# Graph network with five edge passes: the second pass turns its denominators back with eight-column matmuls

## The diff under test

In the second pass the denominators are no longer transposed. Each of their four 128x128 blocks is multiplied by the eight columns 0, 16, ..., 112 of the identity, which picks one row of each head, and the 4 x 8 results lie side by side in the PSUM bank. ScalarE then reads 32 contiguous columns in place of every sixteenth of 512. The numerators and the other passes are as before.

```diff
+        head_columns = w("ident").rearrange("p (h x) -> p h x", h=HEADS1)[:, :, 0]
...
-                back = [num[:, s, :]] + ([den[:, s, :]] if kind != "sum" else [])
+                back = [num[:, s, :]] + ([den[:, s, :]] if kind in ("soft", "gat") else [])
                 mm = transposes(OUT_BANK[kind], back)
+                if kind == "attn":
+                    for j in range(CH):
+                        mm = pe.matmul(bank(OUT_BANK[kind] + 1)[:, j * HEADS1:(j + 1) * HEADS1],
+                                       den[:, s, j * P:(j + 1) * P], head_columns, start=True, stop=True)
                 mm.then_inc(SEM[e, "turned"], 1)
...
-                    small = bank(b + 1).rearrange("p (c h x) -> p c h x", c=CH, h=h)[:, :, :, 0]
+                    small = bank(b + 1).rearrange("p (c h x) -> p c h x", c=CH, h=h)[:, :, :, 0] if (
+                        kind != "attn") else bank(b + 1, CH * h).rearrange("p (c h) -> p c h", c=CH)
                     nc.scalar.activation(rows_out[:, s, :, D:D + h], small, ACT.Copy).then_inc(SEM[e, "evac"], 1)
```

## What the kernel has to compute

```python
q = (x @ Wq + bq).reshape(n, H, C)                 # H = 8, C = 16
k = (x @ Wk + bk).reshape(n, H, C)
v = (x @ Wv + bv).reshape(n, H, C)
e = (edge_attr @ We).reshape(-1, H, C)
alpha = jnp.einsum('ehc,ehc->eh', q[dst], k[src] + e) / jnp.sqrt(jnp.float32(C))
amax = jax.ops.segment_max(alpha, dst, num_segments=n)
ex = jnp.exp(alpha - amax[dst])
denom = jax.ops.segment_sum(ex, dst, num_segments=n)
alpha = ex / (denom[dst] + 1e-16)
msg = (v[src] + e) * alpha[:, :, None]
out = jax.ops.segment_sum(msg.reshape(-1, H * C), dst, num_segments=n)
```

## Baseline

| what | value |
|---|---|
| median of 3 runs | 3360.73 us (3357.36 to 3361.23) |
| profiled execution, its own time | 3369.17 us |
| its span in the trace | 3367.3 us |
| TensorE matmul busy (PE) | 2335.4 us, 69% |
| TensorE weight load busy (PEld) | 1829.0 us, 54% |
| VectorE busy (DVE) | 2533.5 us, 75% |
| ScalarE busy (ACT) | 1904.7 us, 57% |
| GpSimd busy (POOL) | 2336.7 us, 69% |

### One profiled run, no edit

The page is one execution under the profiler, slowest core; times in us unless marked ns, Lnnn a source line. Parts: engine busy times, 40 slices in busy tenths (PEclk is TensorE's granted clock), DMA queues, the critical chain, the costliest instruction groups (busy, mean ns, idle before and its releaser), DMA issues.

```text
span 3367.3 us, 62445 instructions
## 1 busy us (share of the span) xinstructions
PE 2335.4 (69%) x14450; PEld 1829.0 (54%) x14450; DVE 2533.5 (75%) x3166; ACT 1904.7 (57%) x3635; POOL 2336.7 (69%) x2164
## 2 busy tenths in 40 slices
PE   2343345789999995867666656777777567777775
PEld 2333333467777772445555543666666556666663
DVE  5434334569999995268888865999999659999995
ACT  2111111657777773657667665777777447777772
POOL 7777774377777772077777775777777577777772
PEclk8555556989999997867878877999999879999998
DMA  7555552267777771146666653778778458777772
GB/s 252 130 128 128 124 131 84 67 174 210 209 210 210 210 210 48 31 138 193 188 179 193 188 177 102 204 209 213 211 214 213 117 165 214 207 208 213 208 207 55
DMA packets 653451, 570.00 MB, mean 169 GB/s; under 512 B 72094, under 2 KB 597844, under 8 KB 652858
## 3 DMA queue, kind: packets, MB, share of 16 engines
q0 software_dynamic: 88336, 220.66, 25.4%
q1 hardware_dynamic: 298106, 175.62, 20.0%
q10 hardware_dynamic: 266928, 172.84, 16.2%
HBM read 385.82 MB, written 183.22 MB: 169 GB/s over the span
## 4 chain that ended last, share of the span: by engine, by line
PE 26%; DMA 25%; POOL 23%; issue 15%; ACT 6%; DVE 3%; ACTq 1%; SPq 1%; DVEq 0%; POOLq 0%
DMA sums_d<-rows_out 23%; POOL rows_in L554 21%; PE PS L700 6%; PE PS L761 3%; PE PS L693 3%; PE PS L562 3%; PE PS L744 2%; PE PS L698 2%; DMA rows_in<-e_table,src 1%; ACT clip L1202 1%; ACT rows_out L1231 1%; PE PS L682 1%; POOL R L536 1%; ACT L1704 1%; PE PS L722 1%
## 5 line engine op out<-in xcount | busy, mean ns | idle before, releaser
L554 POOL DMA_INDIRECT rows_in<-e_table,src x1568 | 1741.6, 1111 | 612.9 <-issue 445.6
L1225 ACT ACTIVATE rows_out<-PS 128x512 f32<-128x512 f32 x490 | 291.0, 594 | 542.2 <-PE PS L761 532.9
L1099 DVE TENSOR_TENSOR_SCAN den<-rw,den,pw 128x512 f32<-128x512 f32 x388 | 497.3, 1282 | 95.4 <-PE PS L761 92.1
L1099 DVE TENSOR_TENSOR_SCAN num<-rw,num,pv 128x512 f32<-128x512 f32 x388 | 490.9, 1265 | 0.0
L1202 ACT ACTIVATE clip<-xd 128x512 f32<-128x512 f32 x784 | 484.5, 618 | 5.1 <-DVE xd L1077 3.8
L554 POOL DMA_INDIRECT rows_in<-in_x,src x392 | 392.7, 1002 | 128.3 <-issue 118.2
L721 PE MATMUL PS<-W,rows_in 128*128 128x128 f32 x784 | 229.9, 293 | 269.5 <-ACT one_hot L1180 267.0
L761 PE MATMUL PS<-W,num 128*128 128x128 f32 x1960 | 368.2, 320 | 41.8 <-ACT rows_out L1225 24.4
L1025 DVE TENSOR_TENSOR_SCAN num<-flag_b,num,PS 128x512 f32<-128x512 bf16 x97 | 124.1, 1279 | 281.4 <-PE PS L761 281.4
L761 PEld LDWEIGHTS PS<-W,num 128*128 128x128 f32 x1960 | 270.5, 165 | 97.7 <-issue 87.5
L665 PE MATMUL PS<-W,rows_in 128*128 128x128 f32 x392 | 108.4, 432 | 279.7 <-DMA rows_in<-in_x,src 269.9
(11 more groups left out here) (311 smaller groups left out, 4885.7 us busy)
## 6 DMA issues: line engine op xcount, KB each, us to landing
win<-e_window SPq DMA_DIRECT2D x1176, 64.0 KB
sums_d<-rows_out ACTq DMA_DIRECT2D x196, 268.0 KB
sums_d<-rows_out ACTq DMA_DIRECT2D x98, 512.0 KB, 2.9
flag_b<-flags_d SPq DMA_DIRECT2D x294, 128.0 KB
sums_d<-rows_out ACTq DMA_DIRECT2D x98, 272.0 KB
sums_d<-rows_out ACTq DMA_DIRECT2D x98, 256.0 KB, 2.5
rows_in<-e_table,src POOLq DMA_INDIRECT x1568
S<-in_ea SPq DMA_DIRECT2D x98, 256.0 KB
```

The lines of the kernel that those rows point to most:

```text
L554: pool.indirect_dma_start(rows_in[:, x.r, j, 0:k], None, table_d[e], bass.IndirectOffsetOnAxis(ap=src[:, c:c + 1], axis=0)).then_inc(SEM[e ...
L1099: nc.vector.tensor_tensor_scan(out[:, s, :], rw[:, s, :], x, init, ALU.mult, ALU.add).then_inc(SEM[e, n], 1)
L1225: nc.scalar.activation(rows_out[:, s, :, 0:D], bank(b).rearrange("p (c d) -> p c d", d=D), ACT.Copy).then_inc(SEM[e, "evac"], 1)
```

## Timing with the edit

Run time went up by 1.0%.

The kernel with the change takes 3394.43 us (median of 4 runs, 3391.7 to 3397.17) against 3360.85 us before (3357.36 to 3361.23): ratio 1.0102, 95% interval 1.0085 to 1.012, slower by 33.6 us. The forecast was 3406 us, in a range of 3385 to 3422.

What follows compares the result with a forecast made beforehand. The prediction took TensorE to bound the second pass, paced by weight loads: 0.97 - 0.51 = 0.46 us more per group, times 98, adds 45 us. It forecast 3406 us, range 3385 to 3422 us.

Steps and rivals of the forecast that it cites:

- TensorE paces the pass: Second pass, about 714 to 1300 us: TensorE sets the pace, 99.93 us busy of a hundred, one group per 5.93 us.
- an ordinary f32 matmul is two passes: Denominators' four blocks: eight loads replace four, taking 0.97 us as in an existing matmul with 128x128 stationary and 4 columns.
- The sum: Second pass, per group: 0.97 us of loads less 0.51 us for four transposes, 0.46 us on the path, 98 times: 45 us.
- The strongest way not to be slower: New eight-column passes stream at about 0.06 us, eight cost 0.51 us, time stays 3361 us; chance within 0.2%: 0.07.

## Review

### Why the prediction was right, and where it was too high

**The cause.** The change is slower by 33.6 us (1.0%, 3360.85 to 3394.43 us) because it turns four single-pass transposes per group into four ordinary f32 matmuls, and each of these runs as two passes, a weight load with its matmul. TensorE, which paces the second pass, gets eight passes (0.97 us of loads) in place of four (0.47 us of loads), 98 times. Narrow columns buy nothing: with all 128 columns in the same ordinary matmuls the turn was the same 6.367 us and the kernel took 3392.39 us, against 3354.75 us for the kernel before on the same chip. With only two of the four blocks multiplied, so four passes, it took 3354.34 us, that of before. Between 8 and 128 columns the cost goes by the number of passes, not by the columns and not by the change of form. It is 33.6 us and not the forecast 45 because, before the change, TensorE waited a mean of about 0.1 us per group for a block that ScalarE makes, and part of the added work fell into that wait.

The Trainium skill, on its page "Perfetto Trace Analysis", section "Transposes", says that logical transposes should be done as transposes and not as standard matmuls. This case agrees, with 0.97 us of loads for four blocks against 0.47.

**That TensorE paces the pass, in an unbroken line of work with ScalarE off the path**: right after the change, and only nearly so before it. TensorE is busy for 99.93 us of a hundred before and 100.00 after, while VectorE's share fell from 92.20 to 86.85 us, and the pass took 33.0 us more (605.85 against 572.82), which is the whole difference. Before the change, though, TensorE's loads waited in about half of the groups for a one-hot block that ScalarE makes, in gaps that the busy share does not show.

**That an ordinary f32 matmul is two passes, paced as in the existing four-column matmul**: right. Eight loads of that older matmul took 0.97 us, and so do those of the new line. Whether the load itself or the issue of each pair sets the pace was not told apart by any run.

**The sum, eight loads of 0.97 us less half of the 1.02 us for eight transposes, 0.46 us per group, all on the path, times 98, 45 us**: the mis-sized step. The added work was right, but not all of it lay on the path. The sum took one turn of 5.93 us for the time of every group. The mean was 6.031 us: in 41 of 80 turns TensorE stood up to 0.3 us ahead of the queries until ScalarE had made the one-hot block. The longer turning back of the denominators, which comes just ahead of that wait, fills it, so of about 0.44 us (6.37 - 5.93) only 0.336 us (6.367 - 6.031) lengthened the mean turn, and 98 of these are 33 us. With the ranks and the one-hot block moved earlier in both kernels no turn waits, and the same change then costs 0.457 us per group and 45.2 us in all, the forecast's number. That the 0.46 us came out so closely is in part luck: counted from the first load of a piece to the first of the next, where nothing waits, the eight passes take 0.89 us and the four transposes 0.44, so both terms of the difference were 0.07 to 0.08 us too high, and the errors cancel.

**The strongest way not to be slower, that the new passes stream at 0.06 us each**: did not happen. Their loads start about 0.11 us apart, eight in 0.89 us.

### What to carry to other kernels

Count the passes of TensorE, not the columns: turning a 128x128 f32 block as a transpose is one pass and as an ordinary matmul two, and eight columns in place of 128 didn't repay that. Before multiplying an addition by the number of groups, take several turns of the pacing chain and see whether they are equally long; where some are longer, find the wait, for added work just ahead of it is partly free (here 12 of 45 us).

### What the runs showed that was not expected

The order of its matmuls changed TensorE's own time. With the ranks' 512-column bf16 matmul moved from just ahead of the transposes to ahead of the values' bf16 matmul, the shortest turn fell from 5.93 to 5.76 us without the change, and the time by 22.5 us, more than the 10 us of waiting that the move was meant to remove. In the chain the eight transposes shrink from 1.02 to 0.87 us. The timeline of the reordered kernel, weight loads alone, shows where the difference lies. In it L698 and L700 are the two parts of the keys' and the values' work, L682 is the ranks and L761 the transposes:

```profile
1003.41 0.09 PEld L698 LDWEIGHTS PS<-S,We_kv 63*128 63x128 bf16 x1 [0.23 <-issue]
1003.73 0.97 PEld L700 LDWEIGHTS PS<-W,rows_in 128*128 128x128 f32 x8 [0.23 <-issue]
1004.62 0.47 PEld L761 LDWEIGHTS PS<-W,num 128*128 128x128 f32 x4
...
1007.77 0.97 PEld L700 LDWEIGHTS PS<-W,rows_in 128*128 128x128 f32 x8 [0.23 <-issue]
1008.86 0.09 PEld L682 LDWEIGHTS PS<-rank_rows,rank_of 5*128 5x128 bf16 x1
```

The 0.23 us without a load that stood ahead of the transposes, behind the ranks' matmul, is not saved: it now stands ahead of the values' bf16 load, at 1003.41 us. What is saved lies behind the eight f32 passes of L700. Where a bf16 load follows them, it starts 1.09 us after their first load (1007.77 to 1008.86); where the f32 transposes follow, theirs starts after 0.89 us (1003.73 to 1004.62). Of these 0.20 us the numerators' transposes give 0.06 back: it is 0.44 us from their first load to the denominators' first (1004.62 to 1005.06), where it was 0.38 before (1003.32 to 1003.70). In the old order a bf16 load followed in both places of a group, in the new order in one. Why the bf16 load comes later there is open. The move also brought the one-hot block forward, and the two were not run apart.
